# Three projections by one level of Strassen's products, in two phases through DRAM

## Chip, cores and metric

The kernel runs on one core of one Trainium2 chip. The metric is the device time of one execution in microseconds (us), as the median of the runs shown. Engines are named as in the profile: PE is TensorE's matmul, PEld its weight load, DVE VectorE, ACT ScalarE, POOL GpSimd, SP the engine that issues the DMAs (SPq its queue).

## What is computed

Eight sequences of 128 tokens, width 512, 32 heads of 128. Layer norm and RMS norm, cross attention with a position bias and a mask, an output projection with a residual, then a second layer norm and a feed-forward part whose adapters are weighted by a softmax router. Cut to what matters:

```python
h_q = (rmsnorm(x) @ w_q.T).reshape(b, lq, H, DH)          # B=8, L=128, D=512, H=32, DH=128
h_k = (key_value_states @ w_k.T).reshape(b, lk, H, DH)
h_v = (key_value_states @ w_v.T).reshape(b, lk, H, DH)
score = jnp.einsum('bqhd,bkhd->bhqk', h_q, h_k) + position_bias[None]
score = softmax(where(mask, score, -inf))
attn = jnp.einsum('bhqk,bkhd->bqhd', score, h_v).reshape(b, lq, H * DH)
x = x + hidden_states + attn @ w_out.T
x = x + x_norm @ W.T + b + sum_e softmax(q_e.k_e)_e * (x_norm @ A_e.T @ Bm_e.T)
```

All is float32.

## The kernel before

Every projection is made exact enough for float32 by splitting both operands in a high part (type float32r, written by ACT's copy) and a low part (the rest, by DVE's subtraction, `sub` at line 573), and adding three matmuls: high by high, high by low, low by high (`passes`, lines 826 to 828). Scores and probabilities times V are plain float32 matmuls, which the trace shows as two passes of 128 columns each (8 matmuls for four sequences).

The work is cut in 16 groups of two heads, and a group in four blocks: one head by half of the batch (four sequences, 512 tokens). So there are 64 blocks (`BLOCKS`), numbered s, with j = s mod 4. One turn of the loop for a block does on PE, in this order (`step`, tensor part): `scores(s)`, a Q block of the next group (12 matmuls of 128x512), `probs_v(s)` (the previous block's probabilities by V), a K block of the next group (12 of 128x512), a V block (24 of 128x256, since only two heads' weights are at hand), and `output_pair` of an earlier block (12 of 128x512). Everything stays in SBUF; the order is written out by hand, with semaphore waits, and groups 1 to 12 run in a hardware loop (`per_group`).

DVE does for a block: the scores plus bias and mask out of PSUM (line 703), the row maximum (706), the adding of two output tiles to the residual (674), one split of a weight (573), the reciprocal and four scalings of the probabilities (723, 727), the low part of the attention result (573), and the turning of the probabilities (691): 16 `STREAM_TRANSPOSE` instructions of 32 partitions by 128 columns, since one such instruction turns only squares of 32 by 32 and the squares have to land in other partitions. ACT does four exponentials (512), the copies of Q, K, V and of the attention result out of PSUM and one high part of a weight (408). POOL adds bias and mask (342). In the last group PE itself turns the probabilities.

After the blocks comes the feed-forward part, eight steps of one sequence each, on the same engines (lines 997 to 1052).

The lines that the change touches are all but the small ones; these say most:

```python
def passes(o, terms):                                           # L823
    for n, (lh, ll, rh, rl) in enumerate(terms):
        pe.matmul(o, lh, rh, start=(n == 0), stop=False)
        pe.matmul(o, lh, rl, start=False, stop=False)
        m = pe.matmul(o, ll, rh, start=False, stop=(n == len(terms) - 1))

for q in range(0, P, SQUARE):                                   # L689
    for k in range(0, P, SQUARE):
        t = nc.vector.transpose(to[k:k + SQUARE, :, q:q + SQUARE], pr[q:q + SQUARE, :, k:k + SQUARE])
```

Of the kernel before, what the change touches and what calls it, by code (L numbers as in the profile page):

```python
# [13 lines left out]
P = 128  # L35
# [4 lines left out]
HG = 2  # L40
G = H // HG
# [11 lines left out]
QK0, QK1, WV, WO = range(4)  # L53


def build(nc, x, ctx_t, mask, bias, ln_w, wq, wk, wv, wo, f_w, f_b, f_wq, f_wk, f_a, f_bm, out):
    with ExitStack() as ctx:
        def sb(name, shape, dt):
            return ctx.enter_context(nc.sbuf_tensor(name, shape, dt))

        def sem(name):
            return ctx.enter_context(nc.semaphore(name))


        x_hi = sb("x_hi", [P, C, B * P], F32R)
        x_lo = sb("x_lo", [P, C, B * P], F32R)
        c_hi = sb("c_hi", [P, C, B * P], F32R)
        c_lo = sb("c_lo", [P, C, B * P], F32R)
        resid = sb("resid", [P, B, D], F32)
        q_t = sb("q_t", [P, HG, B * P], F32)  # L70
        k_t = sb("k_t", [P, HG, B * P], F32)
        v_sb = sb("v_sb", [P, 2, B, HG * P], F32)
        at_hi = sb("at_hi", [P, HG, B * P], F32R)
        at_lo = sb("at_lo", [P, HG, B * P], F32R)
        raw = sb("raw", [P, 4, 1024], F32)
        wqk_hi = sb("wqk_hi", [P, HG, 2, C, P], F32R)
        wqk_lo = sb("wqk_lo", [P, HG, 2, C, P], F32R)
        wv_hi = sb("wv_hi", [P, 2, C, HG * P], F32R)
        wv_lo = sb("wv_lo", [P, 2, C, HG * P], F32R)
        wo_hi = sb("wo_hi", [P, 2, HG, D], F32R)  # L80
        wo_lo = sb("wo_lo", [P, 2, HG, D], F32R)
        bias_mask = sb("bias_mask", [P, 2, HALF, P], F32)
        mask_neg = sb("mask_neg", [P, B, P], BF16)
        bias_sb = sb("bias_sb", [P, 2, HG, P], F32)
        probs = sb("probs", [P, 2, HALF, P], F32)
        probs_t = sb("probs_t", [P, HALF * P], F32)
# [4 lines left out]
        row_inv = sb("row_inv", [P, 2, HALF], F32)  # L91
        ln_sb = sb("ln_sb", [P, C], F32)
# [4 lines left out]
        minus_half = sb("minus_half", [P, 2, B], F32)  # L97
        rstd, norm_rms = inv_root[:, 0], inv_root[:, 1]


        ctx_raw = [v_sb[:, 1].rearrange("p b n -> p (b n)").rearrange("p (c t) -> p c t", c=C),
                   q_t[:, :, :].rearrange("p h t -> p (h t)").rearrange("p (c t) -> p c t", c=C)]

        x_normed = v_sb[:, 1].rearrange("p b n -> p (b n)").rearrange("p (b d) -> p b d", b=HALF)
        mask_raw = probs_t[:, 0:B * P // 4].bitcast(U8)
        flat_v0 = v_sb[:, 0].rearrange("p b n -> p (b n)")
        flat_q = q_t[:, :, :].rearrange("p h t -> p (h t)")
        flat_k = k_t[:, :, :].rearrange("p h t -> p (h t)")
        fw_raw = raw[:, QK0:QK1 + 1].rearrange("p a n -> p (a n)").rearrange("p (c n) -> p c n", c=C)
        fq_raw = raw[:, WV].rearrange("p (c n) -> p c n", c=C)  # L110

        fw_hi, fw_lo = x_hi[:, :, 0:D], x_lo[:, :, 0:D]
        fq_hi, fq_lo = wv_hi[:, 0], wv_lo[:, 0]
        fka_hi, fka_lo = c_hi[:, :, 0:KA], c_lo[:, :, 0:KA]
        fk_raw = raw[:, QK0].rearrange("p (c n) -> p c n", c=C)
        fa_raw = raw[:, QK1, 0:C * ER].rearrange("p (c n) -> p c n", c=C)
        bm_sb = flat_v0[:, 0:D]
        fb_sb = raw[:, WO, 0:D]
        y_sb = [flat_q[:, i * D:(i + 1) * D] for i in range(2)]
        resid_b = [flat_q[:, (2 + i) * D:(3 + i) * D] for i in range(2)]  # L120
        qka_sb = [flat_k[:, i * QKA:(i + 1) * QKA] for i in range(2)]
        prod = flat_k[:, 2 * QKA:2 * QKA + E * DK]
        at = 2 * QKA + E * DK
        u_sb = [flat_k[:, at + i * ER:at + (i + 1) * ER] for i in range(2)]

        def flat_w(t, head):
            return t[:, head].rearrange("p a c n -> p (a c n)")

        bm_hi, bm_lo = flat_w(wqk_hi, 0)[:, 0:D], flat_w(wqk_lo, 0)[:, 0:D]
        u_hi = [flat_w(wqk_hi, 1)[:, i * P:(i + 1) * P] for i in range(2)]  # L130
        u_lo = [flat_w(wqk_lo, 1)[:, i * P:(i + 1) * P] for i in range(2)]
# [6 lines left out]

        def bank(name):
            return ctx.enter_context(nc.psum_tensor(name, [P, 512], F32))  # L140

        ps_q, ps_k, ps_v, ps_s, ps_pt, ps_pv, ps_o0, ps_o1 = [
            bank(n) for n in ("ps_q", "ps_k", "ps_v", "ps_s", "ps_pt", "ps_pv", "ps_o0", "ps_o1")]
        ps_o = (ps_o0, ps_o1)
        ps_x = (ps_o0, ps_o1, ps_s, ps_pt)
        ps_w = (ps_q, ps_k)
        ps_a = (ps_s, ps_pt)
        ps_yt, ps_ut = ps_v, ps_pv


        ctx_in = [sem(f"ctx_in{i}") for i in range(C + 1)]
        x_in = [sem(f"x_in{i}") for i in range(2)]
        small_in = sem("small_in")
        raw_in = [sem(f"raw_in{i}") for i in range(4)]
        k_raw_in = [sem(f"k_raw_in{i}") for i in range(HG)]
        bias_in = [sem("bias_in0"), sem("bias_in1")]
        fq_in, fw_in, fka_in = sem("fq_in"), sem("fw_in"), sem("fka_in")
        bm_in = sem("bm_in")
        bm_hi_done, bm_lo_done = sem("bm_hi_done"), sem("bm_lo_done")
        bvec_in = sem("bvec_in")  # L160
        stored = sem("stored")

        w_hi_done = [sem(f"w_hi_done{i}") for i in range(4)]
        w_lo_done = [sem(f"w_lo_done{i}") for i in range(4)]
        k0_hi_done = sem("k0_hi_done")
        k0_lo_done = sem("k0_lo_done")
        f_hi_done = sem("f_hi_done")
        f_lo_done = sem("f_lo_done")

        ident_zero = sem("ident_zero")  # L170
        consts_ready = sem("consts_ready")
        mask_ready = sem("mask_ready")
        c_hi_done = sem("c_hi_done")
# [921 lines left out]
```

## Time and profile before

| what | value |
|---|---|
| median of 3 runs | 913.23 us (912.28 to 913.74) |
| span of the profiled execution | 911.0 us |
| busy PE / DVE / ACT / POOL | 896.1 / 720.9 / 345.4 / 106.1 us |
| PE's granted clock, mean | 0.998 |
| DMA | 45.36 MB, mean 50 GB/s |
| 960 small transposes on DVE (L691) | 290.2 us |
| 1536 V matmuls of 128x256 | 3 lines of 145.6, 145.6 and 145.5 us |

The span runs from the first to the last instruction; the rest of the time of a run, about 2 us, lies around it. A matmul's duration is longer than the pace at which matmuls follow one another, as they overlap; the pace is read from the start times in the timeline. The same holds for DVE's instructions.

### The profile page before, as it was taken

The numbers are of one execution on the slowest core, as the hardware profiler recorded it, in microseconds if no ns is written. First come the engines' busy times: TensorE is split into PE (matmuls) and PEld (weight loads), VectorE is DVE, ScalarE is ACT, GpSimd is POOL, SyncE is SP. The second block draws the span as 40 slices with busy tenths as digits, with TensorE's granted clock in tenths as the row PEclk, the third lists the DMA queues.
The fourth block names the chain that finished last, engine by engine and source line by source line (L and its number), as shares of the span: only waits on it lengthen the run. The fifth ranks groups of instructions, "written<-read, shape, count | busy, mean of one in ns | idle before, by whom it ended". The sixth has DMA issues, their size and how long they took to land.

```text
span 911.0 us, 14655 instructions
## 1 busy us (share of the span) xinstructions
PE 896.1 (98%) x5264; PEld 792.9 (87%) x5264; DVE 720.9 (79%) x1826; ACT 345.4 (38%) x905; POOL 106.1 (12%) x97
## 2 busy tenths in 40 slices
PE   6989999999999999999999999999999999999998
PEld 5879888888888888888888888888888888888997
DVE  5899877877787778877787778777887778797764
ACT  4444433333343434343333334343434333434222
POOL 1251110111001110111011100111011101110221
PEclk9999999999999999999999999999999999999999
DMA  8212111110111011110111011101111111010001
GB/s 294 93 49 74 38 38 47 53 47 23 52 46 52 25 50 46 52 35 34 52 46 52 23 52 46 52 24 45 52 46 39 36 53 47 26 53 5 12 35 47
DMA packets 20238, 45.36 MB, mean 50 GB/s; under 512 B 2288, under 2 KB 4464, under 8 KB 19952
## 3 DMA queue, kind: packets, MB, share of 16 engines
q1 hardware_dynamic: 20208, 44.97, 15.1%
q8 instruction: 18, 0.29, 0.1%
q14 instruction: 12, 0.10, 0.0%
HBM read 42.86 MB, written 2.10 MB: 49 GB/s over the span
## 4 chain that ended last, share of the span: by engine, by line
PE 90%; DVE 6%; issue 2%; DMA 1%; POOL 0%; ACT 0%; SPq 0%; POOLq 0%
PE ps_v L828 6%; PE ps_v L827 6%; PE ps_v L826 6%; PE ps_o L826 6%; PE ps_pv L941 6%; PE ps_q L827 6%; PE ps_q L826 6%; PE ps_k L827 6%; PE ps_k L826 6%; PE ps_q L828 6%; PE ps_k L828 6%; PE ps_o L827 6%; PE ps_o L828 6%; PE ps_s L895 6%; DVE probs_t L691 1%
## 5 line engine op out<-in xcount | busy, mean ns | idle before, releaser
L691 DVE STREAM_TRANSPOSE probs_t<-probs 32x128 f32<-32x128 f32 x960 | 290.2, 302 | 12.3
L512 ACT ACTIVATE probs<-probs,neg_max 128x128 f32<-128x128 f32 x256 | 99.8, 391 | 220.0 <-DVE neg_max L706 220.0
L342 POOL TENSOR_TENSOR bias_mask<-bias_sb,mask_neg 128x512 f32<-128x512 f32 x64 | 75.8, 1186 | 692.1 <-DVE probs L703 692.1
L826 PE MATMUL ps_v<-wv_hi,c_hi 128*128 128x256 f32 x512 | 145.6, 284 | 1.5 <-DVE wv_lo L573 1.5
L703 DVE TENSOR_TENSOR probs<-ps_s,bias_mask 128x512 f32<-128x512 f32 x64 | 44.3, 692 | 129.4 <-PE ps_s L895 129.2
L828 PE MATMUL ps_v<-wv_hi,c_lo 128*128 128x256 f32 x512 | 145.6, 284 | 0.0
L827 PE MATMUL ps_v<-wv_lo,c_hi 128*128 128x256 f32 x512 | 145.5, 284 | 0.0
L826 PE MATMUL ps_q<-x_hi,wqk_hi 128*128 128x512 f32 x252 | 103.4, 410 | 0.4 <-DVE wqk_lo L573 0.4
L826 PE MATMUL ps_k<-c_hi,wqk_hi 128*128 128x512 f32 x252 | 103.2, 410 | 0.0
L826 PEld LDWEIGHTS ps_v<-wv_hi,c_hi 128*128 128x128 f32 x512 | 98.8, 193 | 4.2 <-DVE wv_lo L573 1.9
L827 PEld LDWEIGHTS ps_v<-wv_lo,c_hi 128*128 128x128 f32 x512 | 98.8, 193 | 2.3
L828 PEld LDWEIGHTS ps_v<-wv_hi,c_lo 128*128 128x128 f32 x512 | 98.7, 193 | 0.0
L827 PE MATMUL ps_k<-c_lo,wqk_hi 128*128 128x512 f32 x252 | 98.4, 391 | 0.0
L827 PE MATMUL ps_q<-x_lo,wqk_hi 128*128 128x512 f32 x252 | 98.4, 390 | 0.0
L828 PE MATMUL ps_q<-x_hi,wqk_lo 128*128 128x512 f32 x252 | 98.3, 390 | 0.0
L828 PE MATMUL ps_k<-c_hi,wqk_lo 128*128 128x512 f32 x252 | 98.3, 390 | 0.0
L826 PE MATMUL ps_o<-wo_hi,at_hi 128*128 128x512 f32 x240 | 94.4, 393 | 0.0
L827 PE MATMUL ps_o<-wo_lo,at_hi 128*128 128x512 f32 x240 | 94.1, 392 | 0.0
L828 PE MATMUL ps_o<-wo_hi,at_lo 128*128 128x512 f32 x240 | 93.4, 389 | 0.0
L408 ACT ACTIVATE v_sb<-ps_v 128x512 f32<-128x512 f32 x64 | 38.3, 598 | 143.7 <-PE ps_v L828 143.7
L408 ACT ACTIVATE k_t<-ps_k 128x512 f32<-128x512 f32 x64 | 38.3, 598 | 121.4 <-PE ps_k L828 121.2
L674 DVE TENSOR_TENSOR resid<-ps_o,resid 128x512 f32<-128x512 f32 x120 | 76.7, 680 | 0.0
(158 smaller groups left out, 1521.1 us busy)
## 6 DMA issues: line engine op xcount, KB each, us to landing
raw<-wk SPq DMA_DIRECT2D x32, 256.0 KB, 2.9
raw<-wv SPq DMA_DIRECT2D x16, 512.0 KB, 3.3
raw<-wq SPq DMA_DIRECT2D x32, 256.0 KB, 2.6
raw<-wo SPq DMA_DIRECT2D x16, 512.0 KB, 3.4
resid<-x SPq DMA_DIRECT2D x2, 1024.0 KB, 10.6
bias_sb<-bias SPq DMA_DIRECT2D x16, 128.0 KB, 3.2
out<-resid SPq DMA_DIRECT2D x8, 256.0 KB, 2.0
v_sb<-ctx_t SPq DMA_DIRECT2D x4, 256.0 KB, 3.9
```

Of the source, the lines that this page charges most:

```text
L342: nc.gpsimd.tensor_tensor(bias_mask[:, j % 2], one, mask_neg[:, HALF * half:HALF * (half + 1), :], ALU.add).then_inc(bm_ready, 1)
L408: return nc.scalar.activation(o, i, ACT.Copy)
L512: e = nc.scalar.activation(probs[:, j % 2, i, :], probs[:, j % 2, i, :], ACT.Exp, bias=neg_max[:, j % 2, i:i + 1], accum_out=row_sum[:, j ...
L674: a = nc.vector.tensor_tensor(resid[:, 2 * j + i, :], output_banks(n, last)[i][:, :], resid[:, 2 * j + i, :], ALU.add)
L691: t = nc.vector.transpose(to[k:k + SQUARE, :, q:q + SQUARE], pr[q:q + SQUARE, :, k:k + SQUARE])
L703: nc.vector.tensor_tensor(pr, ps_s[:, :].rearrange("p (b k) -> p b k", b=HALF), bias_mask[:, j % 2], ALU.add).then_inc(scores_read, 1)
L826: pe.matmul(o, lh, rh, start=(n == 0), stop=False)
L827: pe.matmul(o, lh, rl, start=False, stop=False)
L828: m = pe.matmul(o, ll, rh, start=False, stop=(n == len(terms) - 1))
L895: m = pe.matmul(ps_s[:, P * i:P * (i + 1)], q_t[:, head, ts], k_t[:, head, ts], start=True, stop=True)
L941: m = pe.matmul(ps_pv[:, P * i:P * (i + 1)], v_sb[:, vp, HALF * (jj // 2) + i, P * (jj % 2):P * (jj % 2 + 1)], probs_t[:, P * i:P * (i + 1 ...
```

## The change

The three projections are no longer 12 matmuls by block. A unit now stands for a 2 by 2 block product: for K and Q, the weights of a pair of heads (halves: the two heads, and the two halves of the width of 512) by all 1024 tokens (halves of the batch); for V, 128 tokens of either half of the batch by the weights of eight heads. The four quarter products that a plain block product needs twice over (eight) become seven products P1 to P7 of sums of quarters (Winograd's order of Strassen's products), each 2 chunks by 3 passes = 6 matmuls of 128x512. V's moving operand is now 512 columns wide. The sums of weight quarters (S1 to S4, four for a unit's weights) are made on POOL, the sums of the context's quarters (T1 to T4) once at the start. The seven products go to PSUM banks in which they go on adding up: P1, P6, P7 and P4 in one bank, with an ACT copy after each (`t1_copy`, `u2_copy`, `u3_copy`, `c21_copy`), P5 and P3 in a second, P2 in a third; three DVE additions (`c11_sum`, `c22_sum`, `c12_sum`) make the other three quarters.

Phase one makes all of K (16 units) and V (16 units) from the context and stores them to DRAM (`spill`, four stores of 256 KB for a unit), then the first Q unit. The last five units of this phase normalise and transpose x. Phase two runs the 64 blocks: `scores(s)`, two products of the next Q unit (one at j = 2), `probs_v(s - 3)`, `output(s - 5)`. K and V of a block come back by DMA (`load_k`, `load_v`, 256 KB each), four blocks ahead. The probabilities are turned by one transposing instruction of 128 partitions by 512 columns (`turn_blocks`), which turns the squares of 32 by 32 in place; four stores to DRAM (`store_blocks`) and one load (`load_turned`) bring the squares to their partitions. POOL multiplies the probabilities by the reciprocal of the row sums (`normed_probs`) and makes the low parts of Q's weights (`pair_low`). Nothing runs in a hardware loop any more. The feed-forward part is as before, but that the last two output tiles and the last `probs_v` are put between its first steps, and part of the splitting of its weights moves to POOL.

The diff, cut to its core:

```diff
-HG = 2
+CHUNKS = 4
+LAG = 3
+OPERANDS = {1: (A11, B11), 2: (A12, B21), 3: (S4, B22), 4: (A22, T4), 5: (S1, T1), 6: (S2, T2), 7: (S3, T3)}
+for _m in range(CHUNKS):
+    STREAM += [("K", 3 * _m + _i, 0) for _i in range(3)] + [("V", _m, _b) for _b in range(HALF)]
+STREAM += [("K", _w, 0) for _w in range(3 * CHUNKS, G + 1)]
...
+            def spill(n, cell):
+                kind, i, b = STREAM[n]
+                row, half = CELLS[cell]
+                sp.wait_ge(cell_out[cell], n + 1)
...
+                sp.dma_start(to, data).then_inc(spilled[n % 2][cell], 16)
...
+            def store_blocks(s):
+                rows = turn_room[s % 2].rearrange("(k c) (q f) -> c k q f", c=SQUARE, f=P)
+                sp.wait_ge(blocks_turned, s + 1)
...
+                for q in range(P // SQUARE):
+                    sp.dma_start(rows[:, :, q, :], blocks_t[SQUARE * q:SQUARE * (q + 1), s % 2, :].rearrange(
+                        "p (k f) -> p k f", f=P)).then_inc(blocks_out, 16)
+            def load_turned(s):
+                sp.wait_ge(blocks_out, 64 * (s + 1))
...
+                sp.dma_start(probs_t[:, s % 2, :], turn_room[s % 2]).then_inc(probs_turned[s % 2], 16)
...
+            def pair_sums(w, first):
+                    tt(ksum[:, 0], r[:, 3], r[:, 2], ALU.add).then_inc(k_summed, 1)
+                    tt(ksum[:, 2], r[:, 0], r[:, 3], ALU.subtract).then_inc(k_summed, 1)
...
+            def normed_probs(s):
+                pool.wait_ge(scale_done, s + 1)
+                by = row_scale[:, s % 2, :].rearrange("p (b o) -> p b o", o=1).to_broadcast([P, HALF, P])
+                tt(probs[:, s % 2], probs[:, s % 2], by, ALU.mult).then_inc(probs_ready, 1)
...
+            def t1_copy(n):
+                act.wait_ge(p_done[1], n + 1)
+                copy(part_t1, unit_bank(n, 1)[:, :]).then_inc(t1_out, 1)
...
+            def c11_sum(n):
+                nc.vector.tensor_tensor(stage[:, n % 2, 0], unit_bank(n, 2)[:, :], part_t1, ALU.add).then_inc(c11_out, 1)
...
-                for q in range(0, P, SQUARE):
-                    for k in range(0, P, SQUARE):
-                        t = nc.vector.transpose(to[k:k + SQUARE, :, q:q + SQUARE], pr[q:q + SQUARE, :, k:k + SQUARE])
-                t.then_inc(probs_turned, 1)
+            def turn_blocks(s):
+                nc.vector.transpose(blocks_t[:, s % 2, :].rearrange("p (k b q) -> p k b q", k=P // SQUARE, b=HALF),
+                                    probs[:, s % 2].rearrange("p b (k c) -> p k b c", c=SQUARE)).then_inc(blocks_turned, 1)
...
+            def product(n, k):
+                first, last = k in (1, 2, 5), k in (4, 2, 3)
+                for h, (lh, ll, rh, rl) in enumerate(terms):
+                    pe.matmul(o, lh, rh, start=first and h == 0, stop=False, skip_group_check=True)
+                    pe.matmul(o, lh, rl, start=False, stop=False, skip_group_check=True)
+                    m = pe.matmul(o, ll, rh, start=False, stop=last and h == 1, skip_group_check=True)
+                m.then_inc(p_done[k], 1)
...
+            for s in range(BLOCKS):
+                scores(s)
+                if n < UNITS:
+                    product(n, (1, 6, 7, 4)[j])
+                if s >= LAG:
+                    probs_v(s - LAG)
+                if n < UNITS and j != 2:
+                    product(n, (2, 5, 0, 3)[j])
+                if s >= LAG + 2:
+                    output(s - LAG - 2)
```

What stands on DVE for one block in the steady part (one with a weight split), first of the kernel before (`probs` by bias, maximum, residual, weight, softmax, turning):

```order
L703 TENSOR_TENSOR probs<-ps_s,bias_mask 128x512
L706 TENSOR_REDUCE neg_max<-probs 128x4
L672 REGISTER_ALU
L674 TENSOR_TENSOR resid<-ps_o,resid 128x512 x2
L576 REGISTER_ALU
L573 TENSOR_TENSOR wqk_lo<-raw,wqk_hi 128x1024
L723 RECIPROCAL row_inv<-row_sum 128x4
L727 TENSOR_SCALAR probs<-probs,row_inv,row_valid 128x128 x4
L573 TENSOR_TENSOR at_lo<-ps_pv,at_hi 128x512
L691 STREAM_TRANSPOSE probs_t<-probs 32x4x32 x16
```

Then the same of the changed kernel, phase two, a block with j = 3 (`stage<-ps,part` is a quarter of Q, `blocks_t` the probabilities turned by squares):

```order
L790 TENSOR_TENSOR stage<-ps,part 128x512
L881 TENSOR_TENSOR resid<-ps,resid 128x512 x2
L917 TENSOR_TENSOR probs<-ps,bias_mask 128x512
L920 TENSOR_REDUCE neg_max<-probs 128x4
L900 STREAM_TRANSPOSE blocks_t<-probs 128x512
L746 TENSOR_TENSOR wo_lo<-room,wo_hi 128x1024
L746 TENSOR_TENSOR at_lo<-ps,at_hi 128x512
L946 RECIPROCAL row_inv<-row_sum 128x4
L948 TENSOR_TENSOR row_scale<-row_inv,row_valid 128x4
```

The 16 small transposes became one, for the block before; the four scalings went to POOL, the residual and a quarter of Q now stand ahead of the scores, and only the output weight is still split here.

What stands on SP's queue in the loop of the kernel before, for most of a group of four blocks (weights and bias only):

```order
L235 DMA raw<-wq 128x512
L236 DMA raw<-wk 128x512
L282 REGISTER_ALU
L238 ISA
L238 DMA raw<-wv 128x1024
L291 REGISTER_ALU
L240 ISA
L240 DMA raw<-wo 128x1024
L298 ISA
L243 ISA
L243 DMA bias_sb<-bias 128x256
```

And in the changed kernel for one block alone, with j = 0 (`room` holds K, V and the raw output weight):

```order
L360 DMA turn_room<-blocks_t 32x4x128 x4
L293 DMA room<-k_room 128x512
L378 DMA room<-wo 128x1024
L297 DMA room<-v_room 128x512
L367 DMA probs_t<-turn_room 128x512
```

The load of the turned probabilities waits on the queue for the four stores ahead of it to land, and the stores of the next block stand behind that load.

## Rows read from the trace of the kernel before

**Rows 1.** The page's head, its busy times, and its chain that ended last.
```profile
span 911.0 us, 14655 instructions
...
PE 896.1 (98%) x5264; PEld 792.9 (87%) x5264; DVE 720.9 (79%) x1826; ACT 345.4 (38%) x905; POOL 106.1 (12%) x97
...
PE 90%; DVE 6%; issue 2%; DMA 1%; POOL 0%; ACT 0%; SPq 0%; POOLq 0%
```

**Rows 2.** Timeline of PE over one block: start us, us, engine, line, operation.
```profile
402.84 1.05 PE L895 MATMUL ps_s<-k_t,q_t 128*128 128x128 f32 x8
403.65 0.48 PE L826 MATMUL ps_q<-x_hi,wqk_hi 128*128 128x512 f32 x1
...
406.47 1.05 PE L941 MATMUL ps_pv<-probs_t,v_sb 128*128 128x128 f32 x8
407.27 0.48 PE L826 MATMUL ps_k<-c_hi,wqk_hi 128*128 128x512 f32 x1
...
410.09 0.28 PE L826 MATMUL ps_v<-wv_hi,c_hi 128*128 128x256 f32 x1
...
412.96 0.40 PE L826 MATMUL ps_o<-wo_hi,at_hi 128*128 128x512 f32 x1
...
415.71 0.49 PE L895 MATMUL ps_s<-k_t,q_t 128*128 128x128 f32 x3
```

**Rows 3.** Timeline of DVE over the same block.
```profile
403.93 0.69 DVE L703 TENSOR_TENSOR probs<-ps_s,bias_mask 128x512 f32<-128x512 f32 x1 [2.34 <-PE ps_s L895]
404.66 0.69 DVE L706 TENSOR_REDUCE neg_max<-probs 128x4 f32<-128x512 f32 x1
405.26 1.28 DVE L674 TENSOR_TENSOR resid<-ps_o,resid 128x512 f32<-128x512 f32 x2
406.46 1.22 DVE L573 TENSOR_TENSOR wqk_lo<-raw,wqk_hi 128x1024 fp32r<-128x1024 f32 x1
407.59 0.17 DVE L723 RECIPROCAL row_inv<-row_sum 128x4 f32<-128x4 f32 x1
...
409.43 5.04 DVE L691 STREAM_TRANSPOSE probs_t<-probs 32x128 f32<-32x128 f32 x16
```

**Rows 4.** Timeline of ACT over the same block.
```profile
405.38 0.40 ACT L512 ACTIVATE probs<-probs,neg_max 128x128 f32<-128x128 f32 x1 [3.48 <-DVE neg_max L706]
...
406.93 0.58 ACT L408 ACTIVATE q_t<-ps_q 128x512 f32<-128x512 f32 x1
407.56 0.60 ACT L408 ACTIVATE at_hi<-ps_pv 128x512 fp32r<-128x512 f32 x1
```

**Rows 5.** Timeline of POOL and DVE where both read SBUF, near the start.
```profile
43.19 5.63 POOL L333 TENSOR_TENSOR resid<-resid,v_sb 128x512 f32<-128x512 f32 x4 [5.93 <-DVE v_sb L635]
...
47.56 2.34 DVE L573 TENSOR_TENSOR wqk_lo<-raw,wqk_hi 128x1024 fp32r<-128x1024 f32 x1 [1.14 <-ACT wqk_hi L408]
```

**Rows 6.** One group of line 573: durations in ns as min/median/max.
```profile
L573 DVE TENSOR_TENSOR wqk_lo<-raw,wqk_hi x34: 684/1215/2342, 5.4 to 766.9; 128x1024 fp32r<-128x1024 f32 x30, 128x512 fp32r<-128x512 f32 x4
```

**Rows 7.** Timeline of SP's queue at the start, three issues in a row.
```profile
1.66 1.37 SPq L250 DMA_DIRECT2D v_sb<-ctx_t  x3
```

**Rows 8.** The page's DMA issues: count, KB each, median us from issue to landing.
```profile
raw<-wq SPq DMA_DIRECT2D x32, 256.0 KB, 2.6
...
resid<-x SPq DMA_DIRECT2D x2, 1024.0 KB, 10.6
...
out<-resid SPq DMA_DIRECT2D x8, 256.0 KB, 2.0
```

**Rows 9.** Windows of the start: busy time of each engine, granted clock, DMA share, GB/s.
```profile
0.00:10.00 10.00, 4.45 (x11) 3.13 (x11) 3.37 (x5) 4.63 (x7) 0.76 (x7) 1.00 0.76 248
10.00:20.00 10.00, 8.53 (x44) 7.58 (x45) 6.92 (x14) 4.67 (x6) 1.96 (x1) 0.83 1.05 396
```

**Rows 10.** Timeline of PE: its longest wait in a block, and the first feed-forward product.
```profile
64.18 1.16 PE L941 MATMUL ps_pv<-probs_t,v_sb 128*128 128x128 f32 x8 [1.95 <-DVE probs_t L691]
...
847.71 0.36 PE L826 MATMUL ps_s<-wv_hi,x_hi 128*128 128x256 f32 x1
```

More of the change, by code:

```diff
@@ new lines, in _ @@
+            for cell in range(4):
+                sp.wait_ge(spilled[0][cell], 16)
+            sp.wait_ge(x_lo_done, 1)
+            sp.wait_ge(x_t_dve, 1)
+            load_k(0)
+            load_k(1)
+            sp.wait_ge(x_t_pool, 2)
+            load_bias(0)
+            load_bias(1)
+            sp.wait_ge(x_lo_done, 5)
+            sp.dma_start(wo_raw, wo[0]).then_inc(wo_in, 16)
+            load_k(2)
+            load_k(3)
+            load_kraw(LAST_EARLY + 2)
+            sp.dma_start(fb_sb, f_b.to_broadcast([P, D])).then_inc(bvec_in, 16)
@@ new lines, in x_turned @@
+            def x_turned(i):
+                half, c = i // C, i % C
+                if c == 0:
+                    pe.wait_ge(normed_done, HALF * (half + 1))
+                if i >= 3:
+                    pe.wait_ge(x_out, i - 2)
+                for b in range(HALF):
+                    m = pe.transpose(ps_x[i % 3][:, P * b:P * (b + 1)], x_normed[:, b, P * c:P * (c + 1)], ident[:, :])
+                m.then_inc(xt_done, 1)
+            pe.wait_ge(consts_ready, 2)
+            product(0, 1)
@@ new lines, in _ @@
+            product(0, 2)
+            product(1, 1)
+            product(1, 2)
+            product(0, 6)
+            product(0, 5)
+            product(0, 7)
+            for n in range(Q0 + 1):
+                early = 0 < n < Q0
+                if early:
+                    product(n + 1, 1)
+                product(n, 4)
+                if early:
+                    product(n + 1, 2)
+                product(n, 3)
+                if n < Q0:
+                    product(n + 1, 6)
+                    product(n + 1, 5)
+                    if n in (27, 28):
+                        for c in range(3):
+                            x_turned(C * (n - 27) + c)
+                    product(n + 1, 7)
+                    if n in (27, 28):
+                        x_turned(C * (n - 27) + 3)
@@ new lines, in scores @@
+            def scores(s):
+                g, j = s // NB, s % NB
+                pe.wait_ge(cell_out[j], Q0 + g + 1)
+                pe.wait_ge(k_in_sem[s % 4], 16 * (s // 4 + 1))
+                if s >= 2:
+                    pe.wait_ge(scores_read, s - 1)
+                q = stage[:, (Q0 + g) % 2, j]
+                for i in range(HALF):
+                    ts = slice(P * i, P * (i + 1))
+                    m = pe.matmul(ps_s[s % 2][:, ts], q[:, ts], k_in[:, s % 4, ts], start=True, stop=True)
+                m.then_inc(scores_done, 1)
@@ new lines, in probs_v @@
+            def probs_v(s):
+                pe.wait_ge(v_in_sem[s % 4], 16 * (s // 4 + 1))
+                pe.wait_ge(probs_turned[s % 2], 16 * (s // 2 + 1))
+                if s > 0:
+                    pe.wait_ge(at_lo_done, s)
+                turned = probs_t[:, s % 2, :].rearrange("p (c b q) -> p c b q", c=P // SQUARE, b=HALF)
+                for i in range(HALF):
+                    ts = slice(P * i, P * (i + 1))
+                    m = pe.matmul(ps_pv[:, ts], v_in[:, s % 4, ts], turned[:, :, i, :], start=True, stop=True)
+                m.then_inc(pv_done, 1)
@@ L1059, with pairs, chunks @@
     from concourse.bass_utils import run_bass_kernel_spmd
[L1061 to L1062 removed]
+    quarters = ((0, 0), (0, 1), (1, 1), (1, 0))
+    def pairs(w):
+        w = np.asarray(w).reshape(G, 2, P, 2, 2, P)
+        return np.stack([w[:, i, :, k].transpose(0, 3, 2, 1) for i, k in quarters], axis=2)
+    def chunks(w):
+        w = np.asarray(w).reshape(CHUNKS, 2, HEADS_HALF * P, 2, 2, P)
+        return np.stack([w[:, i, :, k].transpose(0, 3, 2, 1) for i, k in quarters], axis=1)
     def turned(w):
```

1398 lines of the change are left out of this document (758 added, 640 removed).

## The prediction

> **What bounds the kernel now.** I read the page first: PE is busy 896.1 of 911.0 us, and 90% of the chain that ended last lies on it [rows 1]. As matmuls overlap, a busy PE need not be at its pace, so I took the timeline of one block and read start times only [rows 2]: scores 402.84, Q 403.65, probabilities by V 406.47, K 407.27, V 410.09, output 412.96, next scores 415.71. One block is 12.87 us, without a gap: 0.81 + 2.82 + 0.80 + 2.82 + 2.87 + 2.75. So PE's instructions, back to back, are the bound; DVE, with 720.9 us, is next [rows 1]. Two prices follow. Twelve matmuls of 128x512 take 2.75 us, 0.229 each, and 0.07 more just behind a float32 burst (2.82). V's 24 of 128x256 take 2.87, 0.12 each: half the columns at slightly over half the price, so V costs as much as K or Q and wider operands win almost nothing; the gain must come from fewer products.
>
> 64 blocks are 823.7 us. From the first feed-forward product at 847.71 to the end [rows 10] there are 63.3 us. What is left of 911.0 is 24.0: start, transposes of x, first and last blocks.
>
> **PE's work after.** 48 units of 7 products of 6 matmuls are 2016 matmuls, by 0.229 = 461.7 us; before, Q, K and V were 64 x (2.75 + 2.75 + 2.87) = 535.7. Gain 74.0. Scores and probabilities by V stay: 64 x (0.81 + 0.80 + 2 x 0.07) = 112.0. Output stays: 64 x 2.75 = 176.0. Sum 749.7 (823.7 before). The feed-forward part stays at 63.3.
>
> **Whether phase one keeps PE fed.** A unit is 42 x 0.229 = 9.6 us of PE. I price DVE and ACT at 0.60 us for 512 columns (next start behind the maximum, ACT's copy) and 1.13 for 1024 (406.46 to 407.59) [rows 3, 4]. DVE: three quarters 1.8, at most two V weights 2.3, one pair of K weights 2.0: 6.1. ACT: four copies 2.4, and the same highs, 4.2: 6.6. POOL took 5.63 us for four additions of 512 columns [rows 5], 1.41 each, so I take 2.8 for 1024 and 0.7 for 256: a pair 2.8, two V sums 5.6. Each is below 9.6. PE's nearest waits are for one copy of 0.6 us, with a product of 1.37 us placed between. DMA: a V unit stores 1.05 MB and loads at most 0.9, 200 GB/s, of 396 seen [rows 9]. The V stores are in 512-byte pieces, which no row has; if they double the stores' price, it is 300 GB/s, still below. I take no loss.
>
> **Whether phase two keeps PE fed.** PE's block: 1.75 + 2.75 + on average 10.5 x 0.229 = 2.4, together 6.9 us (4.5 in the last four blocks). DVE's block: residual 1.20, scores 0.73, maximum 0.60, low part 0.60, reciprocal and scale 0.4, three quarters of 0.60 a quarter of Q 0.45, a quarter of a weight 0.28 [rows 3], and the new transpose. Its bounds are 0.60 (time goes by columns, as for the row's other operations of 512) and 5.04 (the sixteen small ones, together the same elements [rows 3]). I take 0.60, as a small one of 128 columns on 32 partitions takes 0.315, about what its columns and a fixed part need; DVE is then 4.9 us. By the Trainium skill (Vector Engine (DVE) Microarchitecture Reference, section 3.8) the transposing front end keeps one element per cycle and lane, which would give the lower bound; no row here has a wide one.
>
> The loop through the softmax runs DVE, ACT, DVE: quarter 0.6, residual 1.2, scores 0.73, maximum 0.7 to the first exponential, exponentials 1.55 (405.38 to 406.93 [rows 4]), reciprocal and scale 0.5: 5.3 us, against 6.9. ACT's exponentials also stand behind `at_high`, thus behind PE's `probs_v` of block s - 3: scores 0.88, product 1.37, then 1.09 from that burst's start to the copy (406.47 to 407.56 [rows 2, 4]), copy 0.63, exponentials 1.55, scale 0.5: 6.0 us into a block of 6.9. This fits with 0.9 to spare. POOL: mask 1.41, scaling 1.41, Q's weights (2.8 + 2.1 + 2.8)/4 = 1.9: 4.7 us.
>
> The turn: transpose, four stores (1.37 for three issues [rows 7], so 1.8), landing 2.0, load issue 0.46, landing 2.6 [rows 8]: 7.5 us. It starts some 3 us into block s + 1 and is wanted 2.3 us into block s + 3, 13 us later. Hidden. SP's own round is 1.8 + 2.0 + 0.46 = 4.3 us, as the loads of K and V are issued inside the landing. DMA 1.34 MB by block: 194 GB/s.
>
> **What is lost around it.** Before, 24.0 us. After: start 17: 3.1 MB, up to the second weight pair, arrive at 10 + 0.62/0.396 = 11.6 us [rows 9], and DVE alone has seven context lows, two sums, two weight pairs and two quarters, 15.4 us, from about 7.5, with waits some 26, when PE has done about eight products (11 us), and POOL's third pair comes 2 us later. Three us more for DVE and POOL getting in each other's way there (below). Transposes of x 3. The end of phase one 3: half_stats and half_normed put some 7 us on DVE in one unit. First blocks of phase two 3.5, as the first turned probabilities come late. Last four blocks, 4.5 us on PE, but 5.3 and some weight splits on DVE and ACT: 4.5. Drain 3. Together 37.
>
> Sum: 749.7 + 63.3 + 37 = 850.0 us of span. The median lies 2.2 above the span (913.23 and 911.0), so **852 us**.
>
> **Rivals.**
>
> Shared port (859). While POOL added two SBUF tensors from 43.19 to 48.82, DVE's subtraction of two SBUF tensors that began at 47.56 took 2.34 us [rows 5], where the median is 1.215 [rows 6]: it waited for POOL's instruction to end. The Trainium skill says so too (SBUF — State Buffer, section Who interferes with whom): a DVE instruction with two SBUF inputs and a POOL instruction that reads SBUF exclude each other for the whole instruction. The trace agrees, with 1.1 us; it speaks against moving sums to POOL. Here the waits of DVE are at most POOL's own time: in the three units with a pair (2.8) and V sums (5.6), DVE's 3.8 + 8.4 = 12.2 goes over 9.6 by 2.6, three times 8 less what is absorbed, 7 us in all. In phase two only small or rare DVE instructions have two SBUF inputs.
>
> Softmax loop (870). If the waits between engines add 1.9 us to the 5.3, the loop is 7.2, and about 60 blocks lose 0.3: 18 us. From 6.9 it decides. Against it: the same steps in [rows 3, 4] have 0.1 between them.
>
> Transpose between the bounds (881). At four times 0.60, 2.4 us, DVE's block is 6.7 with no allowance for waits; with 0.65 of them, 7.35, 64 x 0.45 = 29 us. At 5.04 the block is 9.3: 64 x 2.4 = 154, 1006 us and slower than before.
>
> The turn paces phase two, and the kernel is slower than before (941). On SP's queue, the load of block s waits for its stores, and the next stores stand behind it: a round is 2.3 us plus the landing of the stores. With 2.0 it is 4.3. The stores are now in 512-byte pieces behind K, V and weight loads, and 1 MB loads took 10.6 us to land where the queue was full [rows 8]. Above 4.6 us it becomes the bound, at 5.6 the gain of 61 us is gone (0.95 by 64), and at 6 a block is 8.3: 64 x 1.39 = 89 us more.
>
> That the change doesn't do what it says (bank kept by adding on, or the narrower price of V): the count of 2016 and the 0.229 are fixed; a product's pace could only be worse if accumulating on a bank just read costs time, and I saw no such cost in [rows 2].
>
> **Chances and range.** Forecast 852: 0.57. Port 859: 0.10. Loop 870: 0.10. Transpose 881: 0.08. Turn 941: 0.11. Transpose by elements 1006: 0.04. The forecast's own range is 838 (losses as before, 24) to 866. The range takes in the port, the loop and the transpose at 881 with the port's 7 on top, rounded to 890: 838 to 890, 0.85. Within 0.2% of 913 (about what a measurement of this kernel can tell from no change) only a turn near 5.6 us would lie: 0.01. Faster 0.85, slower 0.14.
>
> **What will show it.** PE starts 9.6 us apart from unit to unit in phase one, and 27.6 us from group to group of four blocks in phase two; if groups take 29 or more, a rival holds, and the wait in front of `scores` or `probs_v` names it: DMA for the turn, DVE for the loop. The transpose's row should read about 0.7 us. DVE's splits in phase one should show some rows a POOL instruction longer. The stores should land in 2 to 3 us. The first unit should end near 24 to 27 us. The prediction is wrong if PE's starts are apart by more than 0.229 inside a product, or if losses around the two phases pass 50 us.

## The result and the profile after

The changed kernel takes 878.80 us (877.85 to 879.61) against 913.49 us of the kernel before in the same series: a ratio of 0.9615, 95% interval 0.9597 to 0.9634. It is faster by 35 us; forecast were 61, to 852 us. The time lies in the range, 27 us behind its likeliest value.

Lines of the changed kernel's page; the first three answer to [rows 1], the last (us from issue to landing at its end) to [rows 8]:

```profile
span 876.2 us, 12663 instructions
...
PE 828.7 (95%) x4192; PEld 699.9 (80%) x4192; DVE 575.1 (66%) x902; ACT 387.3 (44%) x952; POOL 383.9 (44%) x331
...
PE 57%; DVE 4%; issue 1%; POOL 1%; ACT 1%; ACTq 0%; DVEq 0%; POOLq 0%
...
turn_room<-blocks_t SPq DMA_DIRECT2D x256, 64.0 KB, 1.8
```

PE has less to do, but it is busy for 95% of the span instead of 98%. The 57% do not say this: the shares of that line add up to 64%, as the chain is followed back only to 315.38 us, and of what it covers PE is 57 of 64 parts, about the 90% of before. So the place to look is where PE waits, not what it does. In phase two it hardly waits. PE's timeline there, the starts of the scores of five blocks (the answer to [rows 2]):

```profile
402.87 1.05 PE L1135 MATMUL ps<-room,stage 128*128 128x128 f32 x8
...
410.16 1.05 PE L1135 MATMUL ps<-room,stage 128*128 128x128 f32 x8
...
417.44 1.05 PE L1135 MATMUL ps<-room,stage 128*128 128x128 f32 x8
...
423.37 1.05 PE L1135 MATMUL ps<-room,stage 128*128 128x128 f32 x8
...
430.66 1.05 PE L1135 MATMUL ps<-room,stage 128*128 128x128 f32 x8
```

Blocks of 7.29, 7.28, 5.93 and 7.29 us are a group of 27.79; 27.6 was forecast. The same timeline at the places that I compare with the forecast; what ended a wait stands in brackets, with the wait:

```profile
33.70 0.79 PE L1085 MATMUL ps<-c_hi,kw_hi 128*128 128x512 f32 x1 [4.90 <-DVE stage L790]
...
65.53 0.47 PE L1085 MATMUL ps<-wide_hi,c_hi 128*128 128x512 f32 x1 [0.27 <-DVE wide_lo L746]
...
101.02 0.47 PE L1085 MATMUL ps<-c_hi,kw_hi 128*128 128x512 f32 x1 [1.22 <-DVE kw_lo L746]
...
318.49 1.53 PE L1097 MATMUL ps<-ident,room 128*128 128x128 f32 x12 [3.11 <-DVE room L821]
...
358.11 1.05 PE L1135 MATMUL ps<-room,stage 128*128 128x128 f32 x8
...
777.78 1.62 PE L1146 MATMUL ps<-probs_t,room 128*128 128x128 f32 x6 [3.53 <-issue]
...
804.90 0.56 PE L1206 MATMUL ps<-wide_hi 128*128 128x256 f32 x1
```

| stretch | forecast, us | measured, us | of the difference |
|---|---|---|---|
| start to the first scores (358.11) | 343.4 | 358.1 | +14.7: start 5.7, three chunk starts 4.2, end of phase one 6.0, products -3.2, small waits 2.0 |
| first scores to the first feed-forward product (804.90) | 436.9 | 446.8 | +9.9: first blocks 1.8 (waits of 5.3 instead of 3.5), fifteen groups 2.8, the remaining 5.3 in the last blocks and the drain, of which 3.0 are a lower clock (below) |
| from there to the end | 69.7 | 71.3 | +1.6, of which 1.3 are a lower clock (below) |
| span | 850.0 | 876.2 | +26.2 |

The forecast's 850.0 is cut here at the same places: 33 units of 42 matmuls at 0.229 with the losses of 20, 3 and 3 are 343.4; the rest of PE's work with 3.5, 4.5 and 3 is 443.3, of which 6.4 (the last product by V and two outputs) come behind the first feed-forward product. A chunk start is the place where DVE splits the first two operands of the next V chunk (93.26 below): PE, by then in the K units that come ahead of that chunk, waits for a low part of K's weights that stands behind them on DVE. Its gap between starts is 1.61 us (99.41 to 101.02) instead of 0.23, three times.

TensorE's clock is a term that the forecast does not have. Windows of the changed kernel in the drain and at the first feed-forward products; the granted clock is the figure ahead of the last two:

```profile
777.30:780.80 3.50, 3.02 (x11) 2.85 (x12) 1.96 (x2) 0.93 (x4) 0.57 (x1) 0.51 0.66 188
791.00:794.50 3.50, 3.50 (x10) 2.72 (x10) 2.00 (x3) 0.40 (x1) 0.00 (x0) 0.51 0.20 52
804.60:808.10 3.50, 3.50 (x18) 3.50 (x17) 1.63 (x4) 0.60 (x1) 0.34 (x1) 0.51 0.00 0
```

About 0.50 is the lower of the clock's two levels, 1.2 GHz instead of 2.4. In the second window matmuls of 128x512 start 0.43 us apart (seven from 791.11 to 794.10) instead of 0.23. Counted so, by starts, the first two windows cost 1.4 and 1.6 us. In the third, twelve matmuls of 128x256 take 2.71 us (804.90 to 807.61), where 0.12 each, the forecast's price of one, would be 1.4. PE had waited 3.53 us ahead of the first window, 2.00 and 1.87 ahead of the others.

DVE's timeline explains the first two terms of the table, the start and the chunk starts. Differences of 1024 columns (low parts, and sums of context quarters), 1.21 us long in [rows 6], last 3.40, and two together 5.55; the transpose at the end answers to [rows 3]:

```profile
10.46 3.40 DVE L828 TENSOR_TENSOR resid<-stage 128x1024 f32<-128x1024 f32 x1
...
15.98 3.40 DVE L746 TENSOR_TENSOR kw_lo<-ksum,kw_hi 128x1024 fp32r<-128x1024 f32 x1
...
22.95 0.68 DVE L782 TENSOR_TENSOR stage<-ps,part 128x512 f32<-128x512 f32 x1
...
26.36 3.40 DVE L746 TENSOR_TENSOR c_lo<-stage,c_hi 128x1024 fp32r<-128x1024 f32 x1
29.69 3.36 DVE L746 TENSOR_TENSOR kw_lo<-ksum,kw_hi 128x1024 fp32r<-128x1024 f32 x1
...
93.26 5.55 DVE L746 TENSOR_TENSOR wide_lo<-room,wide_hi 128x1024 fp32r<-128x1024 f32 x2 [1.56 <-ACT wide_hi L547]
...
759.86 0.70 DVE L900 STREAM_TRANSPOSE blocks_t<-probs 128x512 f32<-128x512 f32 x1
```

POOL's timeline beside it:

```profile
9.64 3.15 POOL L408 TENSOR_TENSOR resid<-stage 128x1024 f32<-128x1024 f32 x1 [2.18 <-DMA stage<-ctx_t]
...
21.90 1.72 POOL L408 TENSOR_TENSOR ksum<-ksum,kraw 128x256 f32<-128x256 f32 x1
...
25.32 3.37 POOL L408 TENSOR_TENSOR resid<-room 128x1024 f32<-128x1024 f32 x1
28.76 3.20 POOL L408 TENSOR_TENSOR resid<-resid,room 128x1024 f32<-128x1024 f32 x1
...
91.98 2.41 POOL L408 TENSOR_TENSOR resid<-room 128x1024 f32<-128x1024 f32 x1
94.35 3.38 POOL L408 TENSOR_TENSOR resid<-room,resid 128x1024 f32<-128x1024 f32 x1
```

POOL's sum that began at 25.32 ends at 28.69; DVE's difference that began at 26.36 and that POOL's sum overlaps ends at 29.76, about its own 1.2 us later. POOL's next sum, begun at 28.76, ends at 31.96, 2.2 behind DVE's end. Each waits for one instruction of the other and then runs alone. That makes DVE's list late, and at 33.70 PE has stood 4.90 us for a cell sum (`c22_sum`, one of the DVE additions that make a quarter of a unit's result) queued behind them.

SP's queue explains the wait at 777.78:

```profile
769.07 0.45 SPq L378 DMA_DIRECT2D room<-wo  x1
769.56 0.44 SPq L388 DMA_DIRECT2D part<-f_wk  x1
770.04 0.43 SPq L389 DMA_DIRECT2D part<-f_a  x1
770.51 0.43 SPq L390 DMA_DIRECT2D part<-f_bm  x1
770.99 0.43 SPq L297 DMA_DIRECT2D room<-v_room  x1
771.51 0.40 SPq L367 DMA_DIRECT2D probs_t<-turn_room  x1
```

The load of block 59's turned probabilities stands behind 1.5 MB of weights and 0.26 MB of V; it took 6.2 us to land, where the median of such loads is 3.9, and landed at 777.7, when PE went on after a gap of 3.80 us between starts.

### The profile page after: what moved, and what is told of

Its sections match the earlier page's. It is cut to its first block, busy times and chain, and to the rows that moved or that the text cites. A ratio compares the mean times of both kernels' runs of the same rounds, so it can differ in the third digit from the quotient of the medians.

```text
span 876.2 us, 12663 instructions
## 1 busy us (share of the span) xinstructions
PE 828.7 (95%) x4192; PEld 699.9 (80%) x4192; DVE 575.1 (66%) x902; ACT 387.3 (44%) x952; POOL 383.9 (44%) x331
## 4 chain that ended last, share of the span: by engine, by line
PE 57%; DVE 4%; issue 1%; POOL 1%; ACT 1%; ACTq 0%; DVEq 0%; POOLq 0%
PE ps L1164 7%; PE ps L1166 7%; PE ps L1165 7%; PE ps L1146 6%; PE ps L1135 6%; PE ps L1085 6%; PE ps L1087 6%; PE ps L1086 6%; PE ps L1206 1%; PE ps L1208 1%; PE ps L1207 1%; PE ps L1245 1%; PE ps L1244 1%; PE ps L1243 1%; POOL ksum L408 1%
## 5 line engine op out<-in xcount | busy, mean ns | idle before, releaser
L1085 PE MATMUL ps<-c_hi,kw_hi 128*128 128x512 f32 x224 | 90.9, 406 | 26.3 <-DVE kw_lo L746 15.3
L1164 PE MATMUL ps<-wo_hi,at_hi 128*128 128x512 f32 x256 | 103.4, 404 | 0.0
L1166 PE MATMUL ps<-wo_hi,at_lo 128*128 128x512 f32 x256 | 101.1, 395 | 0.0
L1165 PE MATMUL ps<-wo_lo,at_hi 128*128 128x512 f32 x256 | 100.4, 392 | 0.0
L1085 PE MATMUL ps<-wide_hi,kw_hi 128*128 128x512 f32 x224 | 96.7, 431 | 0.7 <-ACT part L547 0.7
L1086 PE MATMUL ps<-c_lo,kw_hi 128*128 128x512 f32 x224 | 88.8, 396 | 0.0
L1087 PE MATMUL ps<-c_hi,kw_lo 128*128 128x512 f32 x224 | 88.7, 396 | 0.0
L1085 PE MATMUL ps<-wide_hi,c_hi 128*128 128x512 f32 x224 | 87.3, 390 | 1.2 <-DVE stage L790 1.0
L1087 PE MATMUL ps<-wide_hi,kw_lo 128*128 128x512 f32 x224 | 87.9, 392 | 0.0
L1086 PE MATMUL ps<-wide_lo,kw_hi 128*128 128x512 f32 x224 | 87.5, 391 | 0.0
```

The lines of the kernel that those rows point to most:

```text
L1085: pe.matmul(o, lh, rh, start=first and h == 0, stop=False, skip_group_check=True)
L1086: pe.matmul(o, lh, rl, start=False, stop=False, skip_group_check=True)
L1087: m = pe.matmul(o, ll, rh, start=False, stop=last and h == 1, skip_group_check=True)
L1164: pe.matmul(ps_o[i][:, :], ah, wh, start=(h == 0), stop=False)
L1165: pe.matmul(ps_o[i][:, :], ah, wl, start=False, stop=False)
L1166: m = pe.matmul(ps_o[i][:, :], al, wh, start=False, stop=(h == 1))
```

## The experiments

Each is one edit of the changed kernel (878.80 us, ratio 0.9615), but for the last, which combines several. The diffs are shortened to what they change. The landmark at 65.53 is the same matmul in each run, the first of `wide_hi,c_hi` that waits for DVE. All ratios are to the kernel before, timed on the same chip.

**Sums that only write.** POOL's sums of phase one are left out and become fills.

```diff
-tt(ksum[:, 0], r[:, 3], r[:, 2], ALU.add).then_inc(k_summed, 1)
+nc.gpsimd.memset(ksum[:, 0], 0.5)   # then a wait for it
+nc.gpsimd.memset(ksum[:, 0], 0.5).then_inc(k_summed, 1)
```

> Left out: POOL's sums of phase one (of the pairs up to 17, of the V chunks, the last two operand sums of context and of x) are not computed. Each is two fills of the same output with a constant, one after the other, so that POOL stays busy and writes as many columns, but reads nothing. The changed kernel stands at 878.8 us. Theory (the reading sides of DVE and POOL shut each other out): the differences of 1024 columns on DVE go back from 3.4 to about 1.2 us in the first 45 us, TensorE's wait of 4.9 us before 33.70 goes, the first two units end near 37 to 39 us instead of 44.70, the three gaps of 1.5 us at the chunks' first units go, and the whole takes 863 to 869 us. Rival 1 (DVE is slow whenever POOL works at all): the 3.4 us stay and the time is within 3 us of 878.8. Rival 2 (the start waits for the loads): the DVE differences take 1.2 us but the first two units still end later than 43 us, and the time is above 873 us.

854.35 us, ratio 0.9356 (0.932 to 0.9391): 24 us less, more than the theory's 10 to 15. DVE's groups up to 350 us, count, then busy us and mean ns:

```profile
L758 DVE TENSOR_TENSOR wide_lo<-room,wide_hi 128x1024 fp32r<-128x1024 f32 x19 | 22.5, 1220 | 4.7 <-ACT wide_hi L559 4.7
L758 DVE TENSOR_TENSOR kw_lo<-ksum,kw_hi 128x1024 fp32r<-128x1024 f32 x18 | 22.0, 1221 | 0.0
```

In the changed kernel these two read 1876 and 1518 ns. None is held up any more, PE's wait at 33.70 is gone, and its landmark of 65.53 comes at 53.40; the chunk gaps are gone too. Rivals 1 and 2 fall. But a fill pair is also shorter than a sum under way (1.9 us for 1024 columns against 2.4 and more), so this run alone does not say how much of the 24 us is the sharing.

**Sums as three fills.** The same, longer than POOL's undisturbed sums.

```diff
-nc.gpsimd.memset(o, 0.5)   # once, then a wait for it
+for _ in range(2): nc.gpsimd.memset(o, 0.5)   # a wait for each
 return nc.gpsimd.memset(o, 0.5)
```

> As in the run with two fills (854.35 us, 0.9356 of the kernel before), POOL's sums of phase one are left out, but each stands as three fills of its output, so that POOL is busy for about 2.9 us per 1024 columns and 0.95 us per 256, longer than its undisturbed sums (2.4 and 0.73 us). Theory (what costs is that the sums read while DVE reads): DVE's differences stay at 1.2 us, and the time is 854 to 860 us. Rival (the two fills won because POOL was through with them sooner than with its sums): most of the 24 us come back, 868 to 880 us.

864.45 us, ratio 0.9462 (0.9439 to 0.9485), between both. DVE's means stay at 1220 and 1221 ns and the chunk gaps stay away, as the theory says, but 10 of the 24 us are back. PE's timeline shows the largest part, a wait of 3.6 us:

```profile
32.17 0.80 PE L1098 MATMUL ps<-c_hi,kw_hi 128*128 128x512 f32 x1 [3.61 <-ACT part L560]
```

ACT's timeline shows what its copy stood behind:

```profile
30.58 1.06 ACT L560 ACTIVATE kw_hi<-ksum 128x1024 fp32r<-128x1024 f32 x1 [5.08 <-POOL ksum L418]
```

ACT waited for the third pair's sums, which stand on POOL behind those of the first V chunk. Another 2.7 us are clock: the thirteen matmuls from 32.17 to 37.84 take 5.7 us instead of 3.0, at a granted clock of 0.59 from 32.10 to 39.10, where the run with two fills has 1.00 throughout its first units. So the theory was half of it: besides the exclusion, POOL's own queue at the start is so full that its length counts. What stays is a lower bound: three fills keep POOL busy longer (2.9 us for 1024 columns) than an undisturbed sum (2.41), and 14 of the 24 us are still won.

**Copies in place of sums.** The sums are left out again; POOL copies, and so reads one tile instead of two.

```diff
-tt(ksum[:, 0], r[:, 3], r[:, 2], ALU.add).then_inc(k_summed, 1)
+nc.gpsimd.tensor_copy(ksum[:, 0], r[:, 3]).then_inc(k_summed, 1)
```

> POOL's sums of phase one are left out once more, and each is one copy of one operand into its place: POOL reads one SBUF tile instead of two. Theory A (it is POOL's reading of any tile that shuts out DVE's reading of two): DVE's differences of 1024 columns at the start go on lasting past 2 us where a copy runs, and the time is 862 to 878 us. Theory B (only a POOL instruction that reads two tiles does): the differences take 1.22 us throughout and the time is 852 to 858 us, as with two fills.

858.15 us, ratio 0.9411 (0.9381 to 0.9441). The time is at the edge of theory B, the durations are theory A's. DVE's timeline:

```profile
13.90 2.05 DVE L752 TENSOR_TENSOR kw_lo<-ksum,kw_hi 128x1024 fp32r<-128x1024 f32 x1
```

POOL's timeline at that place:

```profile
13.24 1.64 POOL L411 COPY resid<-stage 128x1024 f32<-128x1024 f32 x1 [1.21 <-DVE resid L837]
```

The copy ends at 14.88 and the difference 1.07 us later: reading one tile is enough to hold DVE. It costs little because a copy of 1024 columns takes 1.04 us undisturbed, a sum 2.41.

**Sums on DVE.** All of them computed, none on POOL.

```diff
-pair_sums(0, True)        # on gpsimd; and all others up to pair 17,
-wide_sums(0, True)        # the V chunks, T3 and T4
+pair_sums(0, True)        # on vector, in its order; as before:
+wide_sums(n // 7 + 1, True)   # behind unit n, n % 7 == 4
```

> The same sums, all computed, but by DVE in its own order instead of by POOL. Theory (the two engines in each other's way cost the start and the chunks' first units): DVE's differences take 1.2 us, first two units end at 36 to 40 us, the gaps at 99, 168 and 236 us go; DVE has some 48 us more to do in phase one (68 sums of 256 columns at about 0.35, 24 of 1024 columns at about 1.2, estimated from its difference of 1024 columns at 1.21 us), which the 9.5 us of a unit hold; 863 to 870 us. Rival (DVE's own queue is what is late in phase one, not the sharing): with 48 us more on it the sums arrive later than before, the gaps grow, 880 to 900 us.

869.61 us, ratio 0.9539 (0.9503 to 0.9575): the upper edge of the theory. A 256-column sum takes 0.42 us on DVE and 0.73 on POOL, a 1024-column one 1.22 and 2.41. The chunk gaps are gone and PE's landmark of 65.53 comes at 59.36. A new wait gives back a part, in PE's timeline:

```profile
330.49 0.80 PE L1102 MATMUL ps<-c_hi,kw_hi 128*128 128x512 f32 x1 [3.75 <-DVE stage L744]
```

A cell sum stands on DVE behind x's four operand sums and a pair's: DVE has the time for them, but not at that place.

**Normalisation earlier.**

```diff
 c22_sum(n)
+if n == 28: half_normed(1)
 ...                       # cell sums, raw_low, sum_low
-if n == 28: half_normed(1)
```

> The second half's normalisation of x stands on DVE ahead of the two cell sums and the pair's two differences of unit 28 instead of behind them. Theory (TensorE's wait of 3.3 us at 315 to 318 us is its place in DVE's queue): the wait goes and nothing else is late, 875 to 876.5 us. Rival (the cell sums that it now delays are wanted as soon): a wait of 1.5 to 3 us shows up at the next products, 877.5 to 879.5 us.

873.94 us, ratio 0.9582 (0.9548 to 0.9617). The wait at 318.49 is gone, and no other took its place: the transposes start at 315.65 without one. The theory holds for the wait; the medians differ by 4.9 us, the traces by 2.9 us at PE's last unit of phase one (355.25 and 352.35). The rest is not this edit's: in the traces it is 1.2 us up to the first feed-forward product and 1.5 behind it, where the granted clock from 800.70 to 804.20 is 1.00 and that part takes 69.8 us instead of 71.3.

**Feed-forward loads later.**

```diff
-if s == NB * (G - 1): load f_wk, f_a, f_bm   # ahead of load_turned(59)
 if s > 0: load_turned(s - 1)
+if s == 60: load f_wk
+if s == 61: load f_a
+if s == 62: load f_bm     # their splits behind the loop
```

> SyncE's loads of f_wk, f_a and f_bm stand behind the turn's transfers of blocks 60, 61 and 62 instead of ahead of those of block 60, and the splits that need them behind the last block. Theory (these 1 MB on the DMA engines hold up the stores of one turn): TensorE's wait of 3.8 us at 774 to 778 us goes, and part of the wait before the first FFN product at 804.90; 873 to 876 us. Rival (the turn's own latency ends last there, as nothing else is left to do beside it): within 1.5 us of 878.8, the wait moves to the next block.

874.87 us, ratio 0.9591 (0.9556 to 0.9625). PE's gap of 3.80 us became 1.74. A new wait of 1.68 us stands at 791.52, for an output sum that my edit had queued behind a split, and the wait before the first feed-forward product is as long as before (2.53 us between starts, before 2.52). The time is the theory's, but only in part by the theory: from the first scores to the first feed-forward product the traces differ by 4.0 us, and all waits of PE there together by 0.9. The rest is the clock: from 770 to 800 us it is granted at 1.00, and at 0.89 in the changed kernel, whose two low windows cost 3.0 us. In each of the eight traces with these loads in their old place a part of the drain runs at about 0.50, in this one and the last one none does up to the transposes ahead of the feed-forward part. That the shorter wait is what keeps the clock up is likely by this, and not tested by itself.

**One product twice.**

```diff
-for h, terms_h in enumerate(terms):
+for h, terms_h in list(enumerate(terms)) * (2 if k == 1 else 1):
```

> Every first product of a unit is computed twice, the second time over the first: 288 matmuls of 512 columns more, 65.3 us at the 0.2267 us of the steady units. Theory (TensorE bounds both phases but for the waits named): 60 to 66 us more than 878.8, 939 to 945 us; the 5 us below are the waits at chunk starts and at the end of phase one, which the longer units hide. Rival (another engine's chain paces the units or the blocks): a good part of the 65 us disappears in it, below 930 us.

933.88 us, 55.1 more, between theory and rival. In the trace, waits of 10.7 us disappeared: three chunk gaps 4.1, at the start 2.7, at the end of phase one 2.5, in the first blocks of phase two 1.4; 65.3 - 10.7 = 54.6, and the two spans (930.6 and 876.2) differ by 54.4. From 384.56 to the scores at 773.20 the blocks take 17.67 us more, which is what 13 products of six matmuls take. So every added matmul is paid in full outside PE's own waits. I had put what disappears at 5.

**The transpose twice.**

```diff
-nc.vector.transpose(to, squares).then_inc(blocks_turned, 1)
+nc.vector.transpose(to, squares).then_inc(turned_once, 1)
+dve.wait_ge(turned_once, s + 1)
+nc.vector.transpose(to, squares).then_inc(blocks_turned, 1)
```

> VectorE transposes every block twice, one after the other: 64 times 0.70 us and a wait for itself more in its softmax work of a block. Theory (TensorE paces the blocks, the turn and VectorE's loop have slack): 0 to 5 us more than 878.8, all of it in the first three and the last four blocks. Rival (VectorE's loop paces a block of phase two): 40 to 50 us more, 919 to 929 us.

884.16 us, 5.4 more, just above the theory's 5, and not 40 to 50; the traced runs differ by 7.7. From the third product by V to the scores ahead of the drain's first wait PE needs 389.68 us against 389.42: DVE's loop has the slack. 3.2 us are in the drain's two waits (6.20 and 3.14 between starts, before 3.80 and 2.39). 2.8 us lie in phase one, which the edit does not touch (last section), and 0.9 in the first blocks.

**All of it, in a better order.** Sums on DVE, each pair's behind the third cell sum of a unit, x's sums spread over units 29 and 30, at the start T3, T4 and a cell sum ahead of the second pair; normalisation early; loads late, with their split behind the output sum that had waited.

```diff
 c22_sum(n)
+if n + 2 in PREPARED: pair_sums(PREPARED[n + 2], ...)
+if n == 29: T1, T2 of x       # T3 stays at the end of 29
+if n == 30: T4 of x
```

> All sums of phase one on VectorE, each pair's sums behind the unit's third cell sum, where VectorE has 3.2 us of idle time; the last two operand sums of context and of x, the second half of the V chunk 0 sums and two of ScalarE's copies moved so that nothing stands ahead of what TensorE waits for; the second half's normalisation early; FFN loads behind the turn, their split behind the output of block 59. Computed alone, the moved sums gave 0.9539 of the kernel before, the loads 0.9591 and the normalisation 0.9582, against 0.9615 of the changed kernel. Theory (the three losses are separate stretches and add, and the order takes another 8 us: 3.3 and 2.2 at the start, 3 at the end of phase one): 0.9615 - 0.0076 - 0.0024 - 0.0033 - 0.009 = 0.939, 853 to 862 us. Rival (what one edit takes away, the next wait gives back): 864 us or more.

851.16 us, ratio 0.9328 (0.9311 to 0.9345), 27.6 us under the changed kernel and 62 under the one before, and somewhat under the theory's 853 to 862. The same landmarks on PE's timeline:

```profile
56.77 0.47 PE L1103 MATMUL ps<-wide_hi,c_hi 128*128 128x512 f32 x1 [0.27 <-DVE wide_lo L703]
...
337.50 1.05 PE L1153 MATMUL ps<-room,stage 128*128 128x128 f32 x8
...
778.57 0.56 PE L1224 MATMUL ps<-wide_hi 128*128 128x256 f32 x1
```

8.8 us come from the start (65.53), 4.4 from the chunk starts and 7.4 from the end of phase one (358.11), 5.7 from the last blocks and the drain (804.90). The edits add, as the theory says. The rest is more than the 8 us expected, but not all of it is the order: the mean granted clock is 0.998 here, 0.990 in the changed kernel and 0.988 to 0.992 in the three single edits that are combined. Of the 5.7 us of the drain some 3.0 are clock; how the rest divides is not shown.

## Where the prediction held and where it missed, step by step

That the time lies in the range is partly luck: the range was widened to 890 for the port's 7 us, the softmax loop and the wide transpose. The last two did not come, and what filled it were terms that the sum had too small.

- **What bounds the kernel: right.** Doubling a product costs its full time outside the waits, and in steady blocks PE's starts are back to back.
- **PE's work: right.** 0.2267 us a matmul, not 0.229 ([rows 2]); units 9.52 us apart, not 9.6.
- **Phase one, "I take no loss": the step that failed.** It compared sums with a unit's length: DVE 6.1 and POOL 5.6 of 9.6 us. The sums do fit, but an instruction that one engine holds up for the other's 2.4 us, at a place where PE waits for it, is lost however idle the rest of the unit is. Three chunk starts lost 4.2 us; the port rival had allowed up to 7 for them, so there its price was of the right order. In all, though, the rival had the mechanism and not the places: three fills won back 14 us, against its 7 and the 3 taken for the start.
- **The start, 17 + 3: mis-sized by 5.7.** I gave the exclusion 3 us. With fills the landmark of 65.53 came 12.1 us sooner, with every sum computed on DVE 6.2, and in the better order 8.8. The seven context differences, the second sums and POOL's list collide there instruction by instruction, and POOL's list is itself too long. The first unit, forecast to end at 24 to 27 us, waited at 33.70 for its last product.
- **End of phase one, 3 us: mis-sized, 9.0 measured.** I counted the DVE time of the normalisation (7 us) but not its place: 3.1 us of wait came from its standing behind two cell sums and two differences. The normalisation moved ahead removed it. The rest follows where a pair's sums and x's operand sums run on POOL and DVE at once (POOL's two sums of 256 columns at 330.18 take 3.26 us).
- **Phase two: right.** Groups 27.79 against 27.6; transpose 0.70 against 0.60; stores of the turn land in 1.8 us (2.0 from [rows 8]), so the turn's rival at 941 never came near; with the transpose doubled the loop still hid it. The rivals of the softmax loop and of the wide transpose fall with it.
- **Last blocks and drain, 7.5 us: mis-sized, 12.8 measured, as the rest of its stretch.** With 6.9 us a block the turn has 13 us; in the last four, where a block has no products, it has not, and I had not looked for what stands on SP's queue there: the three loads that the diff puts at block 60. Of the 5.3 us too few, 3.0 are the lower clock.
- **The clock: no term at all.** It cost the 3.0 us of the drain and 1.3 of the 1.6 behind the first feed-forward product; without it that part is 69.8 us (run with the normalisation earlier), and 69.7 was forecast.
- **My own signs of failure both came.** One was losses over 50 us: they were 876.2 - 749.7 - 63.3 = 63. The other was starts more than 0.229 apart inside a product: in steady units they are 0.227 apart, but 0.43 behind the wait at 33.70 (six of them, at a granted clock of 0.51 from 33.20 to 36.70).

The Trainium skill (SBUF — State Buffer, section Who interferes with whom) says that a DVE instruction with two SBUF inputs and a POOL instruction that reads SBUF shut each other out, and that one which only writes does not. The runs agree on both: 3.40 us beside sums, 2.05 beside copies, 1.22 beside fills. The section calls the shared ports an exclusive lock and says that the order of issue decides who is blocked; the traces agree, as POOL's sums of 256 columns are stretched too, from 0.73 to 1.72 us.

## What to carry to other kernels

Before moving work to an idle engine, ask whether it reads the same memory as an engine whose queue somebody waits for: a sum that is free by its engine's busy share can still cost its whole duration at one place. Price a loss at the stretch where it ends a wait (the start, the start of a chunk, the last blocks), since a mean over a unit shows slack that is not there. And when a latency is hidden by several blocks of work, look at the blocks where that work has run out, and at what else is on the same queue. Before a gain is put down to an edit, compare the granted clock of the same stretch in both traces.

## What the runs showed that I had not expected

- DVE does the same sum in half of POOL's time: 1.22 against 2.41 us for 1024 columns, 0.42 against 0.73 for 256. Taking it off the idle engine cost DVE less than POOL's holding it up.
- A DVE sum with one operand in PSUM is not held up: `stage<-ps,part` at 22.95 took its 0.68 us while POOL's sum from 21.90 to 23.62 was under way.
- The clock's answer to one and the same wait differs. PE waits 3.11 us before x's transposes both in the changed kernel and in the run with the transpose doubled. The window behind it in the changed kernel (the granted clock is the figure ahead of the last two):

```profile
318.00:322.00 4.00, 3.52 (x24) 3.17 (x25) 0.43 (x1) 2.41 (x5) 0.94 (x2) 1.00 0.00 0
```

The same window in the run with the transpose doubled:

```profile
318.00:322.00 4.00, 3.67 (x15) 3.48 (x16) 0.27 (x1) 2.06 (x3) 0.79 (x1) 0.50 0.00 0
```

The second is the lower of the two levels, and 2.8 of the 7.7 us by which the two traces differ. A wait can thus cost more than its length, and how much more differs from run to run.
